# Relation one-hots of a graph kernel: transposed by TensorE from a spread copy, or made in transposed form from record rows

## The chip, the cores and the metric

The kernel runs on one core of a Trainium2 chip. The metric is the device time of one execution in microseconds. Names used below: PE is TensorE, DVE is VectorE, ACT is ScalarE, POOL is GpSimd, SP is SyncE, which here issues DMAs.

## What is computed

A layer of a relational graph network over 6250 nodes with 128 features, 200000 edges and 16 relations. `h` is the layer norm of `x` with the negative part cut off. Each edge gets a value from its source node and its relation, normalised over the edges that share both; it weighs the features of its target node; sums per relation and source node go through a matrix per relation:

```python
semb = h[src] @ tokeys.T;  oemb = h[src] @ toqueries.T;  pemb = relations[rel]
values = exp(sum(semb * pemb * oemb, axis=1) / 128)
fr = src + 6250 * rel
values = values / segment_sum(values, fr)[fr]
output = segment_sum(values[:, None] * h[dst], fr).reshape(16, 6250, 128)
weights = einsum('rb,bij->rij', comps, bases_w)
out = x + relu(einsum('rij,rnj->ni', weights, output))
```

## The kernel before

The nodes are cut into NB = 49 buckets of P = 128. **The first stage** (to about 400 us) makes two things. For each node and relation it writes the message row, `h` times the relation's matrix, to a table `Z` in device memory; and it sorts the edges by the bucket of their source node into a stream of records. A record packs the source's place in its bucket (7 bits), the relation (4 bits) and the row of `Z` that its message stands in.

**The second stage** runs once per bucket `b`. A bucket has at most G = 36 rows of 128 records. Its steps, by engine:

- SP (`bucket`, L329): joins the two halves of a bucket's stream, loads its 36 rows of records into `RL[par]` (36 partitions, one row each; `par` is the parity of `b`), and stores the finished nodes of an earlier bucket (`store_out`).
- PE `turn_records` (L1259) transposes `RL` so that records lie across partitions; DVE `records` (L732) copies that to `RI`, `gather_index` (L771) makes the rows of `Z` in `IDX`.
- POOL `gather` (L481) issues an indirect DMA for each tile of a bucket but the first (30 to 35 of them): 128 rows of `Z` into `Gbuf[par]`, by a column of `IDX` in SBUF. It waits for `idx` (the index), `acc` and `shared` (the buffer was read two buckets ago).
- DVE `tables` (L740) makes one-hots of every record: `OHN` over its 128 places and `OHR` over its 16 relations, by comparing with an iota that lies in PSUM (`iotaP`). A record outside the bucket's range gets a relation above 15 and so an empty one-hot.
- PE `tables` (L1269) counts records per place and relation from both. DVE `own_counts`, PE `sum_counts` and DVE `weights` (L792) turn the counts and the values into a table of weights `BD`.
- ACT `spread_relations` (L1075) copies `OHR` four times over into `ORD`; PE `tables` transposes it in 18 pieces of 128x128 (L1286, two rows of records each) into three PSUM banks (`TPB`); ACT `bucket` copies these to `ORT` (L1101). `ORT` is the one-hot of relations with records along the free axis.
- PE `lookups` (L1300) multiplies `ORT` with `BD` and so has each record's weight for each place; DVE `weighted_onehot` (L818) multiplies by `OHN` into `OW`.
- PE `aggregate` (L1312) sums the gathered rows by `OW` into the bucket's output, when the gathers have landed; DVE `finish` (L829) adds `x`. ACT `shared_tile` (L1082) copies one gathered tile to the next bucket, also when the gathers have landed.

Each engine has its own program; `stepb(b)` of PE runs `turn_records(b+1)`, `tables(b)`, `sum_counts(b)`, `aggregate(b-1)`, `lookups(b)`, and `stepb(b)` of DVE runs `records(b+1)`, `gather_index(b+1)`, `own_counts(b)`, `weights(b)`, `tables(b+1)`, `finish(b-1)`, `weighted_onehot(b)`. Between engines there are counted semaphores: `oht` counts ACT's pieces of `ORT`, `tp` PE's transposes, `lk` the lookups, `ow` the weighted one-hots.

Of the kernel before, what the change touches and what calls it, by code (L numbers as in the profile page):

```python
# [8 lines left out]
F32 = mybir.dt.float32  # L9
# [23 lines left out]
def program(nc, x, src, dst, rel, tokeys, toqueries, relations, comps, bases_w, out):  # L33
# [40 lines left out]
    with ExitStack() as ctx:  # L74
# [3 lines left out]
        def sem(name):  # L78
# [118 lines left out]
        ORD = sb("ORD", [P, G, 4, R], BF16)  # L197
# [4 lines left out]
        O = [sb(f"O{p}", [P, EMB], F32) for p in range(2)]  # L202

# [15 lines left out]
            g_sum_mm g_added g_out g_stored""".split()  # L219
# [34 lines left out]
        TPB = (5, 6, 7)  # L254
# [19 lines left out]
        def _(sp):  # L274
# [42 lines left out]
            with sp.If(bad < 1):  # L317
# [11 lines left out]
                def bucket(b, par, rl_total):  # L329
                    if dyn(b) or b < NB:  # L330

                        sp.wait_ge(s["join"], b * 32 + 16)
                        sp.sem_inc(s["sp_go"], 1)
                        if dyn(b) or 1 <= b < NB - 1:

                            join(b + 1, 0)
                            sp.wait_ge(s["join"], b * 32 + 32)
                            sp.sem_inc(s["sp_go"], 1)
                        if dyn(b) or b >= 2:
                            sp.wait_ge(s["rl_t"], b - 1)  # L340
                            sp.sem_inc(s["sp_go"], 1)
                        load_records(b, par)
                    if dyn(b) or b + 1 < NB:
                        sp.wait_ge(rl[par], rl_total)
                        sp.sem_inc(s["sp_go"], 1)
                        if not dyn(b) and b == 0:
                            join(1, 0)
                            sp.wait_ge(s["join"], 32)
                            sp.sem_inc(s["sp_go"], 1)
                        join(b + 1, 1)  # L350
                    if dyn(b) or b >= 2:

                        store_out(b - 2, par)
# [29 lines left out]
        def _(pool):  # L383
# [19 lines left out]
            g.iota(POSI[:], [[0, 1]], base=TOP, channel_multiplier=-STRIDE)  # L403
            g.iota(PM[:], [[P, G]], base=-P, channel_multiplier=1, allow_small_or_imprecise_dtypes=True)
# [3 lines left out]
            for t, fill in ((identf, 1.0), (ident4k, 4096.0), (ident16, 1.0), (identb, 1.0)):  # L408
# [7 lines left out]
                            pattern=[[1, NB]], channel_multiplier=-1)  # L416
            g.affine_select(out=both[:], in_=both[:], compare_op=ALU.not_equal, fill=1.0, base=0,
# [4 lines left out]
                            pattern=[[-1, NB]], channel_multiplier=1).then_inc(s["const"], 1)  # L422
            g.memset(marks, float(SENT)).then_inc(s["marks_sb"], 1)
# [99 lines left out]
        def _(dve):  # L523
# [207 lines left out]
            with dve.If(bad < 1):  # L731
# [8 lines left out]
                def tables(b, par):  # L740
# [21 lines left out]
                    if dyn(b) or b >= 2:  # L762

                        dve.wait_ge(s["ow"], b * 9 - 9)
                        dve.wait_ge(s["ord"], b - 1)
# [3 lines left out]
                        .then_inc(s["ohn"], 1)  # L769

# [66 lines left out]
                def stepb(b, par, o_total, turn):  # L837
                    stored["o"] = o_total
                    if dyn(b) or b + 1 < NB:
                        records(b + 1)  # L840
                        gather_index(b + 1, turn)
                    if dyn(b) or b < NB:
                        own_counts(b)
                        weights(b, par)
                    if dyn(b) or b + 1 < NB:
                        tables(b + 1, 1 - par)
                    if dyn(b) or 1 <= b:
                        finish(b - 1, 1 - par)
                    if dyn(b) or b < NB:
                        weighted_onehot(b, par)  # L850
# [14 lines left out]
                dve.wait_ge(s["iota_p"], 4)  # L865
# [4 lines left out]
                tables(0, 0)  # L870
                for b in range(2):
                    stepb(b, b, 0, b + 1)
# [76 lines left out]
        def _(act):  # L949
# [124 lines left out]
            with act.If(bad < 1):  # L1074
                def spread_relations(b, par):  # L1075

                    act.wait_ge(s["ohr"], b + 1)
                    if dyn(b) or b >= 1:
                        act.wait_ge(s["tp"], b)
                    a.copy(ORD[:], OHR[par][:].unsqueeze(2).broadcast_to([P, G, 4, R])).then_inc(s["ord"], 1)  # L1080

# [12 lines left out]
                def bucket(b, par):  # L1094

                    act.wait_ge(s["tp"], b + 1)
                    if dyn(b) or b >= 1:
                        act.wait_ge(s["lk"], b * 5)
                    for k in range(3):
                        n = min(8, G // 2 - 8 * k)  # L1100
                        a.copy(ORT[:, 8 * k:8 * k + n, :].rearrange("p k e -> p (k e)"),  # L1101
                               bank[TPB[k]][:, :].bitcast(BF16)[:, 0:n * P]).then_inc(s["oht"], 1)
                    if dyn(b) or b + 1 < NB:
                        spread_relations(b + 1, 1 - par)
                        shared_tile(b, par)

                spread_relations(0, 0)
# [13 lines left out]
        def _(pe):  # L1121
# [136 lines left out]
            with pe.If(bad < 1):  # L1258
# [10 lines left out]
                def tables(b, par):  # L1269
# [12 lines left out]
                    if dyn(b) or b >= 1:  # L1282
                        pe.wait_ge(s["oht"], b * 3)
                    pe.wait_ge(s["ord"], b + 1)
                    for k in range(G // 2):
                        mm = t_.transpose(bank[TPB[k // 8]][:, :].bitcast(BF16)[:, k % 8 * P:(k % 8 + 1) * P],  # L1286
                                          ORD[:, 2 * k:2 * k + 2, :, :].rearrange("p k x r -> p (k x r)"), identb[:])
                    mm.then_inc(s["tp"], 1)
# [11 lines left out]
                def lookups(b):  # L1300
                    pe.wait_ge(s["oht"], b * 3 + 3)
# [104 lines left out]
```

## Time and profile before

| | us |
|---|---|
| median of 3 runs | 2394.21 (2393.59 to 2394.29) |
| the profiled execution | 2393.87 |
| its span, first to last instruction | 2392.2 |
| busy: POOL | 1648.2 (69%) |
| busy: DVE | 1364.3 (57%) |
| busy: PE | 1309.1 (55%) |
| busy: ACT | 461.5 (19%) |

Busy time is an average over two stages. The first is a pipeline of PE, ACT and DVE; the second, from the first gather at 421.9 us on, is where the change lies. The rows that follow give the start and the length of instructions; "idle before" in square brackets is how long an engine sat still ahead of one, and what ended that.

### The profile page before, as it was taken

To read this page: it belongs to the slowest core of one execution; us is meant where nothing else is said; L and a number is where in the kernel's file an instruction comes from. 1 tells how busy PE (TensorE), PEld (TensorE's weight loads), DVE (VectorE), ACT (ScalarE), POOL (GpSimd) and SP (SyncE) were. 2 spreads that over 40 slices of the span, in tenths; PEclk is the share of its full clock that TensorE was granted. 3 is DMA by queue.
4 is the path that set the end of the run, shared out by engine and by line. 5 is a ranking of instruction groups with operands and counts; after the bars stand their busy time and mean duration, and the time that the engine had idled before them with its cause. 6 is when DMAs were issued, how large, how long until landed. Compare 5 with 4: busy or idle time off the path is not lost.

```text
span 2392.2 us, 32426 instructions
## 1 busy us (share of the span) xinstructions
PE 1309.1 (55%) x9121; PEld 981.1 (41%) x9122; DVE 1364.3 (57%) x2385; ACT 461.5 (19%) x918; POOL 1648.2 (69%) x1804
## 2 busy tenths in 40 slices
PE   3999996445454545454545454544444444544454
PEld 2676764334343434343434343434343434343434
DVE  7999997755554454555454545454545454545451
ACT  4666663101010101010101010101010101010100
POOL 3444443777777777777777777777777777777776
PEclk8999998667676667666666676776667676667676
DMA  6444442122121111111111111111111121111112
GB/s 159 148 162 152 157 156 96 52 57 57 55 56 55 55 56 56 56 56 56 56 55 55 55 56 56 56 56 55 56 54 57 55 57 55 57 55 56 54 55 47
DMA packets 99825, 170.47 MB, mean 71 GB/s; under 512 B 32491, under 2 KB 48612, under 8 KB 99575
## 3 DMA queue, kind: packets, MB, share of 16 engines
q0 software_dynamic: 51776, 104.48, 15.5%
q1 hardware_dynamic: 47672, 65.57, 8.1%
q10 hardware_dynamic: 352, 0.14, 0.0%
q8 instruction: 10, 0.16, 0.0%
q14 instruction: 15, 0.12, 0.0%
HBM read 112.24 MB, written 59.59 MB: 72 GB/s over the span
## 4 chain that ended last, share of the span: by engine, by line
POOL 60%; issue 20%; PE 14%; POOLq 1%; DMA 1%; DVE 0%; SPq 0%; ACT 0%; ACTq 0%; DVEq 0%
POOL arena L492 60%; PE bank L1199 7%; PE bank L1184 3%; PE bank L1152 1%; POOLq L483 1%; DMA bucket_streams<-REC,IDXW 1%; PE bank L1191 1%; PE bank L1165 0%; PE bank L1192 0%; PE bank L1174 0%; POOLq L496 0%; PE bank L1210 0%; PE bank L1319 0%; DMA arena<-Z_messages,IDX 0%; PE bank L1211 0%
## 5 line engine op out<-in xcount | busy, mean ns | idle before, releaser
L492 POOL DMA_INDIRECT arena<-Z_messages,IDX x1568 | 1481.0, 944 | 486.9 <-issue 477.6
L1319 PE MATMUL bank<-arena 128*128 128x128 f32 x3528 | 511.3, 318 | 625.7 <-DMA arena<-Z_messages,IDX 624.3
L1319 PEld LDWEIGHTS bank<-arena 128*128 128x128 f32 x3528 | 502.5, 233 | 636.0 <-issue 620.5
L833 DVE SCALAR_TENSOR_TENSOR O<-bank,X 128x128 f32<-128x128 f32 x49 | 14.3, 291 | 581.4 <-PE bank L1319 581.4
L1091 ACT COPY arena<-arena 128x128 f32 x48 | 14.3, 298 | 1680.1 <-DMA arena<-Z_messages,IDX 1680.1
L825 DVE TENSOR_TENSOR arena<-stage,bank 128x512 f32<-128x512 bf16 x441 | 267.9, 680 | 0.9 <-PE bank L1307 0.6
L768 DVE TENSOR_TENSOR stage<-bank,NLF 128x4608 bf16<-128x4608 f32 x49 | 242.4, 4947 | 0.0
L1307 PE MATMUL bank<-pay_all 128*128 128x256 bf16 x882 | 136.3, 283 | 113.4 <-DVE arena L825 108.6
L1276 PE MATMUL bank<-stage,OHR 128*128 128x512 bf16 (+1 forms) x441 | 191.9, 603 | 3.5 <-DVE arena L825 3.4
L453 POOL DMA_INDIRECT bucket_streams<-REC,IDXW x50 | 54.0, 1080 | 201.3 <-ACT REC L1022 190.3
L1199 PE MATMUL bank<-WT,HT 128*128 128x512 f32 x392 | 185.6, 613 | 0.0
L784 DVE TENSOR_TENSOR pay_all<-bank,T 128x512 f32<-128x512 f32 x98 | 63.1, 686 | 163.8 <-PE bank L1276 163.8
L1307 PEld LDWEIGHTS bank<-pay_all 128*128 128x128 bf16 x882 | 75.1, 99 | 161.7 <-DVE arena L825 150.1
L1034 ACT COPY stage<-bank 128x512 f32<-128x512 f32 x196 | 114.7, 585 | 36.2 <-PE bank L1199 35.1
L1101 ACT COPY pay_all<-bank 128x1024 bf16<-128x1024 bf16 x147 | 107.7, 805 | 14.5 <-PE bank L1286 12.2
L1080 ACT COPY ORD<-OHR 128x2304 bf16<-128x2304 bf16 x49 | 104.5, 2132 | 27.5 <-DVE OHR L766 27.5
L1276 PEld LDWEIGHTS bank<-stage,OHR 128*128 128x128 bf16 (+1 forms) x441 | 56.5, 138 | 125.8 <-issue 120.0
L1267 PE MATMUL bank<-identf,RL 36*128 36x36 f32 x49 | 14.1, 288 | 165.6 <-DMA RL<-bucket_streams 165.5
L1199 PEld LDWEIGHTS bank<-WT,HT 128*128 128x128 f32 x392 | 64.5, 190 | 82.6 <-ACT stage L1034 59.2
L1297 PE MATMUL bank<-identf,VR 128*128 128x128 f32 x98 | 26.8, 362 | 121.1 <-DVE CX L790 121.1
L790 DVE TENSOR_REDUCE CX<-pay_all 128x128 f32<-128x1024 f32 x49 | 91.4, 1866 | 0.0
L1267 PEld LDWEIGHTS bank<-identf,RL 36*128 36x128 f32 x49 | 8.7, 177 | 181.9 <-issue 181.9
(211 smaller groups left out, 1706.2 us busy)
## 6 DMA issues: line engine op xcount, KB each, us to landing
Z_messages<-stage SPq DMA_DIRECT2D x192, 256.0 KB
arena<-Z_messages,IDX POOLq DMA_INDIRECT x1568, 2.5
X<-in_x SPq DMA_DIRECT2D x4, 768.0 KB, 13.2
out<-O SPq DMA_DIRECT2D x48, 64.0 KB
bucket_streams<-bucket_streams SPq DMA_DIRECT2D x97, 18.0 KB
arena<-in_L_gnn_bases_w SPq DMA_DIRECT2D x1, 1024.0 KB, 15.5
bucket_streams<-arena SPq DMA_DIRECT2D x1, 882.0 KB
RL<-bucket_streams SPq DMA_DIRECT2D x49, 18.0 KB
```

The lines of the kernel that those rows point to most:

```text
L492: g.indirect_dma_start(Gbuf[par][:, k, :], None, Z, bass.IndirectOffsetOnAxis(IDX[turn][:, k:k + 1], 0))\
L768: v.tensor_tensor(OHN[par], over_b(iotaP, G), over_t(NLF[:], P), ALU.is_equal)\
L790: v.tensor_reduce(CX[:], own8.rearrange("p t n -> p n t"), AX.X, ALU.add).then_inc(s["cx"], 1)
L825: v.tensor_tensor(OW[:, n:n + 4, :], OHN[par][:, n:n + 4, :], bank[LKB[k % 2][h]][:, :].rearrange("p (t n) -> p t n", t=4), ALU.mult)\
L1034: a.copy(ZS[par][:, k * 512:(k + 1) * 512], bank[4 + k % 2][:, :]).then_inc(s["z_sb"], 1)
L1080: a.copy(ORD[:], OHR[par][:].unsqueeze(2).broadcast_to([P, G, 4, R])).then_inc(s["ord"], 1)
L1101: a.copy(ORT[:, 8 * k:8 * k + n, :].rearrange("p k e -> p (k e)"), bank[TPB[k]][:, :].bitcast(BF16)[:, 0:n * P]).then_inc(s["oht"], 1)
L1184: mm = t_.matmul(DM[:, h * NS:(h + 1) * NS], OHS[par][:, t, :], PAY[par][:, t, :, :].rearrange("p x b -> p (x b)"), start=(t % HC == 0), s ...
L1199: t_.matmul(bank[4 + k % 2][:, :], HT[par][:], WT[:, 4 * k:4 * k + 4, :].rearrange("p r i -> p (r i)"), start=True, stop=True).then_inc(s[ ...
L1276: mm = t_.matmul(bank[k % 2][0:n * R, :], OHR[par][:, k // 2 * 8:k // 2 * 8 + n, :].rearrange("p k r -> p (k r)"), OHN[par][:, 4 * k:4 * k ...
L1307: mm = t_.matmul(bank[LKB[k % 2][m // 2]][:, m % 2 * 2 * P:(m % 2 + 1) * 2 * P], ORT[:, 4 * k + m, :], BD[:].rearrange("p t n -> p (t n)") ...
L1319: return t_.matmul(bank[2][:, 0:EMB], OW[:, k, :], Gbuf[par][:, k, :], start=start, stop=stop)
```

## The change

The transposed one-hots `ORT` are no longer transposed from `OHR`. DVE's new `relation_rows` works on the record rows as they lie in `RL` (36 partitions, 128 records each). It copies them to integers, takes out the relation, adds 16 for each side on which a record lies outside the bucket's range, and has in `ROWR` one number per record. The last operation spreads it: `RHS[k, m, e]` is `ROWR[k, e]` where row `k` belongs to pair `m` of rows (`k` is 2m or 2m+1), else 0, by a product with the mask `PAIR`. Five PE matmuls with the selector `SEL` (1 where the parity of row `k` is that of the half of the partitions) put the relation number of each record on 64 partitions, in five pieces of up to four pairs, in banks 5, 6, 7, 5, 6. ACT makes the one-hot: the square of (number less the partition's relation) into `SQ`, then 1 less that, cut off at 0, into `ORT`. `spread_relations`, `ORD` and the transposes go. `SQ` and the scratch rows lie in tiles that the second stage left unused.

```diff
+        RLI = HT[0][0:G, :].bitcast(I32)
+        INVR = HT[1][0:G, :]
+        RELR = PR[0][0:G, :].bitcast(I32)
+        ROWR = PR[1][0:G, :]
+        SQ = WT[:].rearrange("p r i -> p (r i)")[:, 0:G // 4 * P].bitcast(BF16)
...
-        TPB = (5, 6, 7)
+        TPB = (5, 6, 7, 5, 6)
+        PAIRS = [range(4 * c, min(4 * c + 4, G // 2)) for c in range(5)]
...
                         if dyn(b) or b >= 2:
                             sp.wait_ge(s["rl_t"], b - 1)
+                            sp.wait_ge(s["row"], b * 5 - 9)
...
+            g.iota(PMR[:], [[1, P]], base=-P, channel_multiplier=P, allow_small_or_imprecise_dtypes=True)
+            g.memset(PAIR[:], 1.0)
...
+            g.affine_select(out=PAIR[:], in_=PAIR[:], compare_op=ALU.is_ge, fill=0.0, base=0,
+                            pattern=[[-2, G // 2]], channel_multiplier=1)
...
+            g.affine_select(out=PAIR[:], in_=PAIR[:], compare_op=ALU.is_ge, fill=0.0, base=1,
+                            pattern=[[2, G // 2]], channel_multiplier=-1).then_inc(s["mask"], 1)
...
+                def relation_rows(b, par):
+
+                    dve.wait_ge(s["rl_t"], b + 1)
+                    if dyn(b) or b >= 1:
+                        dve.wait_ge(s["rhs"], b)
+                    v.tensor_copy(RLI, RL[par][:, :]).then_inc(s["row"], 1)
+                    v.tensor_scalar(INVR, PMR[:], LOHI[0:G, bass.ds(b, 1)], None, ALU.is_lt).then_inc(s["row"], 1)
+                    dve.wait_ge(s["row"], b * 5 + 1)
+                    v.tensor_scalar(RELR, RLI, 7, R - 1, ALU.logical_shift_right, ALU.bitwise_and).then_inc(s["row"], 1)
+                    dve.wait_ge(s["row"], b * 5 + 2)
+                    v.scalar_tensor_tensor(out=INVR, in0=PMR[:], scalar=LOHI[0:G, bass.ds(b + NB, 1)], in1=INVR,
+                                           op0=ALU.is_ge, op1=ALU.add).then_inc(s["row"], 1)
+                    dve.wait_ge(s["row"], b * 5 + 4)
+                    v.scalar_tensor_tensor(out=ROWR, in0=INVR, scalar=float(R), in1=RELR, op0=ALU.mult, op1=ALU.add)\
+                        .then_inc(s["row"], 1)
+                    dve.wait_ge(s["row"], b * 5 + 5)
+                    if dyn(b) or b >= 1:
+                        dve.wait_ge(s["tp"], b * 5)
+                    v.tensor_tensor(RHS[:], over_b(ROWR, G // 2), over_t(PAIR[:], P), ALU.mult).then_inc(s["rhs"], 1)
...
                         tables(b + 1, 1 - par)
+                        relation_rows(b + 1, 1 - par)
                     if dyn(b) or 1 <= b:
                         finish(b - 1, 1 - par)
...
+                v.tensor_scalar(QI[:, 1:2], QI[:, 0:1], R - 1, None, ALU.bitwise_and).then_inc(s["masks"], 1)
+                v.memset(RCOL[:, 1:2], 1.0).then_inc(s["iota_p"], 1)
+                v.tensor_copy(SEL[:, P // 2:P], PARI[0:G, 1:2].broadcast_to([G, P // 2])).then_inc(s["iota_p"], 1)
+                v.tensor_scalar(SEL[:, 0:P // 2], PARI[0:G, 1:2].broadcast_to([G, P // 2]), 0.0, None, ALU.is_equal)\
+                    .then_inc(s["iota_p"], 1)
+                dve.wait_ge(s["masks"], 3)
+                v.tensor_scalar(RCOL[:, 0:1], QI[:, 1:2], -1.0, None, ALU.mult).then_inc(s["iota_p"], 1)
...
-                    act.wait_ge(s["tp"], b + 1)
+                    if dyn(b) or b >= 1:
+                        act.wait_ge(s["ort"], b)
+                    for c, m in enumerate(PAIRS):
+                        act.wait_ge(s["tp"], b * 5 + c + 1)
+                        a.activation(SQ[:, m[0] * P:(m[-1] + 1) * P], bank[TPB[c]][:, 0:len(m) * P], ACT.Square,
+                                     bias=RCOL[:, 0:1]).then_inc(s["oht"], 1)
+                    act.wait_ge(s["oht"], b * 5 + 5)
                     if dyn(b) or b >= 1:
                         act.wait_ge(s["lk"], b * 5)
...
+                    a.activation(ORT[:].rearrange("p k e -> p (k e)"), SQ, ACT.Relu, bias=RCOL[:, 1:2], scale=-1.0)\
+                        .then_inc(s["ort"], 1)
...
-                        pe.wait_ge(s["oht"], b * 3)
-                    pe.wait_ge(s["ord"], b + 1)
-                    for k in range(G // 2):
...
+                        pe.wait_ge(s["oht"], b * 5)
+                    pe.wait_ge(s["rhs"], b + 1)
+                    for c, m in enumerate(PAIRS):
+                        if c >= 3:
+                            pe.wait_ge(s["oht"], b * 5 + c - 2)
+                        t_.matmul(bank[TPB[c]][:, 0:len(m) * P], SEL[:], RHS[:, m[0]:m[-1] + 1, :].rearrange("k m e -> k (m e)"),
+                                  start=True, stop=True).then_inc(s["tp"], 1)
```

On DVE in the loop, between the two one-hots of `tables` and `finish`, there stand before (OHR, OHN by their tiles; O is the output of `finish`):

```order
L766 TENSOR_TENSOR OHR<-bank,RRF 128x576
L768 TENSOR_TENSOR stage<-bank,NLF 128x4608
L833 ISA
L833 SCALAR_TENSOR_TENSOR O<-bank,X 128x128
L822 REGISTER_ALU
```

and now, with HT and PR the scratch rows (line numbers are those of the changed kernel):

```order
L785 TENSOR_TENSOR stage<-bank,NLF 128x4608
L793 CAST HT<-RL 36x128
L794 TENSOR_SCALAR HT<-PMR,LOHI 36x128
L795 ISA
L796 TENSOR_SCALAR PR<-HT 36x128
L797 REGISTER_ALU
L798 SCALAR_TENSOR_TENSOR HT<-PMR,LOHI,HT 36x128
L800 REGISTER_ALU
L801 SCALAR_TENSOR_TENSOR PR<-HT,PR 36x128
L803 REGISTER_ALU
L806 TENSOR_TENSOR RHS<-PR,PAIR 36x2304
L870 ISA
```

Six DVE operations have come in ahead of `finish`, the last of them over 2304 columns with both inputs in SBUF. On PE, `tables` and `sum_counts` (L1297, L1298) and the start of `aggregate` (L1319) stood like this, with the semaphores that each waits for:

```order
L1276 MATMUL bank<-stage,OHR 64x512
L1286 MATMUL bank<-identb,ORD 128x128 [waits s_ord,s_oht]
L1286 MATMUL bank<-identb,ORD 128x128 x17
L1297 MATMUL bank<-identf,VR 128x128 [waits s_ri,s_vr,s_cx,s_v]
L1298 MATMUL bank<-CX,RS 128x128
```

and stand now:

```order
L1318 MATMUL bank<-stage,OHR 64x512
L1330 MATMUL bank<-RHS,SEL 128x512 [waits s_rhs,s_oht]
L1330 MATMUL bank<-RHS,SEL 128x512 x2
L1330 MATMUL bank<-RHS,SEL 128x512 [waits s_oht]
L1330 MATMUL bank<-RHS,SEL 128x256 [waits s_oht]
L1340 MATMUL bank<-identf,VR 128x128 [waits s_ri,s_vr,s_cx,s_v]
L1341 MATMUL bank<-CX,RS 128x128
L1356 TENSOR_LOAD ROWI
L1356 ISA x2
L1362 MATMUL bank<-arena 128x128 [waits s_ow,s_gat0]
```

The last two selector matmuls now wait for ACT's first two squares, ahead of `sum_counts`. ACT's own order in the loop is now `shared_tile` of the bucket before, the squares, the rectifier.

## Rows read from the trace of the kernel before

**Rows 1.** The page: span, chain of work by engine, ScalarE's PSUM copy (busy, mean ns).

```profile
span 2392.2 us, 32426 instructions
...
POOL 60%; issue 20%; PE 14%; POOLq 1%; DMA 1%; DVE 0%; SPq 0%; ACT 0%; ACTq 0%; DVEq 0%
...
L1034 ACT COPY stage<-bank 128x512 f32<-128x512 f32 x196 | 114.7, 585 | 36.2 <-PE bank L1199 35.1
```

**Rows 2.** The gather line: count, ns min/median/max, first and last start us.

```profile
L492 POOL DMA_INDIRECT arena<-Z_messages,IDX x1568: 940/944/1038, 421.9 to 2379.5; - x196
```

**Rows 3.** Timeline of one bucket: start us, us, engine, line, operation, idle before.

```profile
1010.60 0.76 PE L1297 MATMUL bank<-identf,VR 128*128 128x128 f32 x2 [2.73 <-DVE CX L790]
...
1011.83 0.29 DVE L799 TENSOR_SCALAR WC<-bank 128x128 f32<-128x128 f32 x1 [1.58 <-PE bank L1298]
...
1016.65 0.18 DVE L745 TENSOR_SCALAR NLI<-RI 128x36 int32<-128x36 int32 x1
...
1018.83 4.95 DVE L768 TENSOR_TENSOR stage<-bank,NLF 128x4608 bf16<-128x4608 f32 x1
1019.38 0.94 POOL L492 DMA_INDIRECT arena<-Z_messages,IDX  x1 [0.30 <-issue]
...
1023.32 0.30 ACT L1091 COPY arena<-arena 128x128 f32 x1 [35.33 <-DMA arena<-Z_messages,IDX]
1023.53 2.19 ACT L1101 COPY pay_all<-bank 128x1024 bf16<-128x1024 bf16 x3
...
1025.60 2.13 ACT L1080 COPY ORD<-OHR 128x2304 bf16<-128x2304 bf16 x1
...
1033.64 0.29 DVE L833 SCALAR_TENSOR_TENSOR O<-bank,X 128x128 f32<-128x128 f32 x1 [9.87 <-PE bank L1319]
1033.87 5.47 DVE L825 TENSOR_TENSOR arena<-stage,bank 128x512 f32<-128x512 bf16 x9
...
1041.38 0.29 PE L1267 MATMUL bank<-identf,RL 36*128 36x36 f32 x1 [3.17 <-DMA RL<-bucket_streams]
...
1041.67 4.16 PE L1276 MATMUL bank<-stage,OHR 128*128 128x512 bf16 x9
```

**Rows 4.** Timeline, two places where a gather and a `weights` subtraction meet.

```profile
613.11 0.29 DVE L806 TENSOR_TENSOR WC<-WC,W 128x128 f32<-128x128 f32 x1
613.17 1.04 POOL L492 DMA_INDIRECT arena<-Z_messages,IDX  x1 [0.30 <-issue]
...
614.52 0.94 POOL L492 DMA_INDIRECT arena<-Z_messages,IDX  x1 [0.30 <-issue]
...
1331.44 0.36 DVE L804 TENSOR_TENSOR WC<-WC,W 128x128 f32<-128x128 f32 x1
...
1331.47 0.94 POOL L492 DMA_INDIRECT arena<-Z_messages,IDX  x1 [0.30 <-issue]
```

**Rows 5.** Timeline of the first stage, VectorE beside POOL's scatter and copy.

```profile
87.47 1.04 POOL L453 DMA_INDIRECT bucket_streams<-REC,IDXW  x1 [3.80 <-ACT REC L1022]
...
88.02 1.09 DVE L563 TENSOR_TENSOR OHB<-iotaB,q 125x1600 f16<-125x1600 f16 x1
...
89.52 0.18 POOL L442 CAST IDXW<-POS 100x1 int32 x1
...
103.46 0.99 DVE L619 TENSOR_TENSOR M<-OHB,BT 125x1600 f16<-125x1600 f16 x1 [0.39 <-ACT BT L1000]
...
103.47 1.02 POOL L442 CAST IDXW<-POS 100x1 int32 x1
```

**Rows 6.** Timeline: start of PE, first records on DVE, the last two aggregates on PE.

```profile
10.37 0.45 PE L1125 MATMUL bank<-identf,wload 128*128 128x128 f32 x1 [10.37 <-DMA rload<-in_L_gnn_comps]
...
420.54 0.20 DVE L738 CAST RI<-bank 128x36 int32<-128x36 f32 x1 [8.99 <-PE bank L1267]
...
2344.71 9.86 PE L1319 MATMUL bank<-arena 128*128 128x128 f32 x72 [16.54 <-DMA arena<-Z_messages,IDX]
...
2382.80 5.92 PE L1319 MATMUL bank<-arena 128*128 128x128 f32 x26 [5.73 <-DMA arena<-Z_messages,IDX]
```

More of the change, by code:

```diff
@@ L196, in program @@
         VR = sb("VR", [P, 8, R], F32)
-        ORD = sb("ORD", [P, G, 4, R], BF16)
+        RHS = sb("RHS", [G, G // 2, P], BF16)
+        PMR = sb("PMR", [G, P], F32)
+        PAIR = sb("PAIR", [G, G // 2], F32)
+        SEL = sb("SEL", [G, P], BF16)
+        RCOL = sb("RCOL", [P, 2], F32)
         RS = sb("RS", [P, 8, R], F32)
@@ L218, in program @@
             g_edges g_prep g_mask g_cnt_mm g_counted g_idx g_rows g_turn_mm g_turned g_lk g_own g_msg
-            g_sum_mm g_added g_out g_stored""".split()
+            row rhs ort mask g_sum_mm g_added g_out g_stored""".split()
         s = {n: sem("s_" + n) for n in names}
@@ L764, in tables @@
                         dve.wait_ge(s["ow"], b * 9 - 9)
-                        dve.wait_ge(s["ord"], b - 1)
                     v.tensor_tensor(OHR[par][:], over_b(iotaP[:, 0:R], G), over_t(RRF[:], R), ALU.is_equal)\
@@ L864, in _ @@
                 v.tensor_tensor(X3[:], T8[:, 0:3], T8[:, 4:7], ALU.add).then_inc(s["iota_p"], 1)
-                dve.wait_ge(s["iota_p"], 4)
+                v.tensor_scalar(QI[:, 1:2], QI[:, 0:1], R - 1, None, ALU.bitwise_and).then_inc(s["masks"], 1)
[5 more added lines that the diff above has]
+                v.tensor_scalar(RCOL[:, 0:1], QI[:, 1:2], -1.0, None, ALU.mult).then_inc(s["iota_p"], 1)
+                dve.wait_ge(s["mask"], 1)
+                dve.wait_ge(s["iota_p"], 8)
                 dve.wait_ge(s["x3"], 1)
@@ L870, in _ @@
                 tables(0, 0)
+                relation_rows(0, 0)
                 for b in range(2):
@@ L1074, in _ @@
             with act.If(bad < 1):
[L1075 to L1080, printed above, removed]
                 def shared_tile(b, par):
@@ L1094, in bucket @@
                 def bucket(b, par):
-                    act.wait_ge(s["tp"], b + 1)
+                    if dyn(b) or b >= 1:
[5 more added lines that the diff above has]
+                    act.wait_ge(s["oht"], b * 5 + 5)
                     if dyn(b) or b >= 1:
                         act.wait_ge(s["lk"], b * 5)
[L1099 to L1102, printed above, removed]
+                    a.activation(ORT[:].rearrange("p k e -> p (k e)"), SQ, ACT.Relu, bias=RCOL[:, 1:2], scale=-1.0)\
+                        .then_inc(s["ort"], 1)
                     if dyn(b) or b + 1 < NB:
-                        spread_relations(b + 1, 1 - par)
                         shared_tile(b, par)
-                spread_relations(0, 0)
                 bucket(0, 0)
@@ L1300, in lookups @@
                 def lookups(b):
-                    pe.wait_ge(s["oht"], b * 3 + 3)
+                    pe.wait_ge(s["ort"], b + 1)
                     pe.wait_ge(s["bd"], b * 2 + 2)
```

3 lines of the change are left out of this document (removed).

## The prediction, written before the changed kernel was run

> **What bounds the kernel now.** I read the chain of work that ended last first. GpSimd (POOL) has 60% of it and "issue" 20%; TensorE has 14%, VectorE and ScalarE round to nothing [rows 1]. Then the gather line by itself: 1568 indirect DMAs, 49 buckets of 32, the first at 421.9 us and the last at 2379.5, each 940 to 1038 ns and half of them within 944 [rows 2]. So one starts every (2379.5 - 421.9) / 1567 = 1.249 us: 0.94 of work and a gap of 0.30 whose releaser is "issue" [rows 3]. In the second stage POOL waits for nobody, and the other engines run in its shade: per bucket of 32 x 1.249 = 39.98 us VectorE sat 9.87 us before its `finish` alone [rows 3]. Whatever the change does on TensorE, ScalarE and VectorE therefore costs nothing as long as (a) their loop stays under 40 us, and (b) it does not make a gather itself longer. Whatever it saves there gains nothing either. (a) and (b) are the whole question.
>
> **(a) The loop beside the gathers.** The change brings in a wait that crosses engines. The fourth selector matmul needs bank 5 back, so it waits for the first square; ScalarE makes that only behind `shared_tile` of the bucket before, and this waits for the last gather of that bucket to land. Behind the waiting matmul on TensorE are queued `sum_counts` and `aggregate`; behind those, on VectorE, `weights`. So what ran at 1010 to 1017 us in the trace moves behind the landing at 1023.32. I count from that landing, with the durations of [rows 3] where not said otherwise. The first square starts at +0.21, as the copy did (1023.53). It takes about 0.59, as ScalarE's copy of 128x512 from PSUM [rows 1]. The fifth matmul follows the second square at +1.4 and takes 0.46 (4.16 / 9). From the first matmul of `sum_counts` to `weights` it is 1.23 (1010.60 to 1011.83): +3.0. `weights` takes 4.82 (to 1016.65): +7.9. The next `tables` takes 7.13 (to 1023.78): +15.0. Then comes the new `relation_rows`: five small operations of 0.29 to 0.35 with hand-overs between them, estimated at 1.75, and the wide product, 2.55 (below): +19.3. From `finish` over the store, the join and the load of records to TensorE's next turn it is 7.74 (1033.64 to 1041.38): +27.0. The turn and the nine count matmuls take 4.45: +31.5; three selector matmuls 1.4: +32.9. The next landing comes at +39.98. Some 7 us are left, so the loop stays hidden. The other way round the loop, through the weighted one-hots (5.47 behind `finish`), comes to +25.1 and is shorter. `aggregate` (10 us, from +3) ends at +13, before `finish` can run at +19, and POOL needs it only when the gathers of the next bucket but one begin, at about +37.5. ScalarE loses the 2.13 us spread and three copies, gains five squares and one rectifier over 2304 columns: it idles most of the bucket either way. SP's new wait is for VectorE's read of the records two buckets back, which lies ahead of the `finish` that SP has already waited for. Cost of (a): nothing, and 7 us of reserve per bucket.
>
> **Setup and end.** Five more small VectorE operations (some 1.2 us with their hand-overs) stand before the loop, where VectorE sat 8.99 us until the first records were turned; four more POOL operations at the start (under 1 us) end long before TensorE's first matmul, which waits until 10.37 us for a load [rows 6]. At the end 26 matmuls took 5.92 us, 0.228 each, where the 72 of the bucket before took 9.86, 0.137 each [rows 6]: the two rates belong to two levels of the granted clock. If the new order left the faster one, 2.4 us would be gained. I take zero.
>
> **(b) What the new VectorE work does to a gather.** This decides it. In the trace the long gathers are not spread at random. The `weights` subtraction L806 (two inputs in SBUF, 128x128) ran 613.11 to 613.40; the gather that began at 613.17 took 1.04 instead of 0.94, and the next one 0.94 again [rows 4]. Read as a lock, the gather came to its access 0.13 us after its start (613.30) and was held 0.10 until the subtraction ended. The counterpart: at 1331.44 a subtraction began, a gather at 1331.47 reached its access only 0.16 after the subtraction's start; the gather kept its 0.94 and the subtraction took 0.36 [rows 4]. So the hold begins between 0.16 and 0.19 us after the operation's start; I take 0.17. The first stage shows that a hold lasts as long as the VectorE operation: POOL's copy of window indices takes 0.18, but 1.02 when it falls on the 0.99 us product L619, whose inputs both lie in SBUF [rows 5]. And operations with one input in PSUM hold nobody: during 4.95 us of L768 (iota from PSUM) gathers run at 0.94 [rows 3]. All long VectorE operations of the second stage are of that sort; those with two SBUF inputs are some 0.3 us short.
>
> The change adds a long one. `RHS = ROWR x PAIR` reads both inputs from SBUF, 2304 columns in f32. Its price from the two ends: 0.29 at 128 columns [rows 4] and 4.95 at 4608 [rows 3], 1.04 ns a column, so 0.29 + 2176 x 1.04 ns = 2.55 us. It holds from 0.17 to 2.55, for 2.38 us. That is more than the 1.249 us between gathers, so wherever it falls one gather runs into it. The first access lies 0 to 1.25 us into the hold, so the gather waits 2.38 down to 1.13 us, 1.76 in the middle. POOL never idles, so each wait moves everything behind it: 49 executions (one ahead of the loop, 48 in it) make 55 to 117 us, 86 in the middle. The offset from a landing to the product (about 16.7 us) is known to half a microsecond at best, mostly by TensorE's clock, which is too coarse to choose a phase within 1.25; so I take the middle. Two of the small new operations have two SBUF inputs as well: each 0.35 long meets a gather in 0.18 / 1.25 of the cases and holds it 0.09, together about 1 us in all; at most 49 x 2 x 0.18 = 18 if every one met, nothing if none. I take 2 with the cast of the records.
>
> The Trainium skill, "SBUF — State Buffer", section "SBUF: two separate sides", calls the port pair that VectorE and GpSimd share an exclusive lock, taken by a VectorE operation with two SBUF inputs against a GpSimd operation that reads SBUF. By that rule the trace agrees, except that the hold begins 0.17 us late.
>
> **Sum.** The profiled execution took 2393.87 us (span 2392.2), 0.3 below the median of 2394.21. 2393.9 + 86 + 2 = 2482, 3.7% slower.
>
> **Rivals.** *No hold* (ends on the other side): the gather's access slips past this operation, because it covers only 36 partitions, or reads its second input once per 128 columns. Then (a) alone counts: 2394, or 2391.5 with the faster clock at the end. Against it: in the trace nothing with two SBUF inputs let a gather through once it was 0.19 us old; for it: no such operation on 36 partitions stands in the second stage for longer than 0.3 us. It decides from the point where a gather during the product shows 0.94. 10%.
> *Everything stops*: not one access but the whole gather needs the port. Then each product costs its whole hold, 49 x 2.38 = 117, with the 2 above 2513. Against it: the scatter that began at 87.47 ran on to its end at 88.51, while L563, both inputs in SBUF, had been at work since 88.02; it took 1.04, nothing more [rows 5]. 6%. The Trainium skill, same page and section, describes GpSimd locked out and unable to write descriptors while VectorE holds the pair.
> *The loop takes over*: my 32.9 us is short by more than 9, so that TensorE, ScalarE and VectorE pass the new period of 39.98 + 1.8. At 44 us a bucket it would be 2394 + 49 x 4 = 2590. Nothing in the rows is that far off. 4%.
>
> **How the numbers follow.** The hold between its ends has 80%; its own span is 2394 + 55 to 2394 + 117 + 4, so 2449 to 2515, and "everything stops" falls inside. The range 2446 to 2516 leaves out no hold and the loop. A measurement of this kernel tells about 0.2%, 4.8 us, from no change: slower 0.90, same 0.09, faster 0.01.
>
> **What would show it.** In the trace after: the gather line's longest duration between 2.0 and 3.4 us instead of 1.04, with about 49 gathers above 2 us and the rest at 0.94; POOL's busy time up by some 88 us, its number of gathers unchanged; TensorE's selector matmuls four and five at the landing of the bucket before; POOL's releasers still "issue". The prediction is wrong if gathers stay at 0.94 (no hold), if all long ones are at 3.3 (everything stops), or if POOL shows waits for `acc`, `shared` or `idx` (the loop).

## The result, and the profile after

The changed kernel takes 2467.51 us (median; 2463.55 to 2471.74), the kernel before beside it 2394.03 (2392.18 to 2395.02): a ratio of 1.0308, 95% interval 1.0297 to 1.0319. Slower, as forecast, and 14.5 us below the forecast's centre of 2482. The profiled span went from 2392.2 to 2465.0, by 72.8.

The page of the changed kernel, the lines that answer to [rows 1], then the groups of the gather, of the selector matmuls and of the first operation of `weights`:

```profile
span 2465.0 us, 31933 instructions
...
POOL 56%; issue 20%; PE 14%; DVE 3%; DMA 3%; POOLq 1%; SPq 1%; ACT 0%; DVEq 0%; ACTq 0%
...
L510 POOL DMA_INDIRECT arena<-Z_messages,IDX x1568 | 1552.2, 990 | 486.9 <-issue 474.8
...
L1330 PE MATMUL bank<-RHS,SEL 36*128 36x512 bf16 (+1 forms) x245 | 99.2, 481 | 520.3 <-ACT WT L1140 520.3
...
L836 DVE TENSOR_SCALAR WC<-bank 128x128 f32<-128x128 f32 x49 | 14.3, 291 | 504.2 <-PE bank L1341 504.2
...
L1081 ACT COPY stage<-bank 128x512 f32<-128x512 f32 x196 | 114.8, 586 | 36.3 <-PE bank L1241 35.4
```

The gather line by itself answers to [rows 2]:

```profile
L510 POOL DMA_INDIRECT arena<-Z_messages,IDX x1568: 940/944/3322, 424.6 to 2453.4; - x196
...
  issue: 474.8, 1558
  DVE IDX L813: 12.1, 10
```

As many gathers as before and the same median of 944 ns, but the longest takes 3322 instead of 1038, and their releaser is still "issue": POOL is not kept waiting, it works longer. From these rows the whole difference of the spans can be placed. From the first gather's start to the last one's it is 2028.8 us against 1957.6, so +71.2; the first gather starts 2.7 later; and from the last one to the end of the span it is 11.6 against 12.7, so -1.1. Together 72.8.

One bucket of the changed kernel, the answer to [rows 3]:

```profile
1009.72 0.30 ACT L1131 COPY arena<-arena 128x128 f32 x1 [34.80 <-DMA arena<-Z_messages,IDX]
1010.13 2.79 ACT L1140 ACTIVATE WT<-bank,RCOL 128x512 bf16<-128x512 f32 x5
...
1010.88 0.97 PE L1330 MATMUL bank<-RHS,SEL 36*128 36x512 bf16 x2 [10.31 <-ACT WT L1140]
...
1013.03 0.29 DVE L836 TENSOR_SCALAR WC<-bank 128x128 f32<-128x128 f32 x1 [9.64 <-PE bank L1341]
...
1020.09 4.95 DVE L785 TENSOR_TENSOR stage<-bank,NLF 128x4608 bf16<-128x4608 f32 x1
...
1026.17 2.55 DVE L806 TENSOR_TENSOR RHS<-PR,PAIR 36x2304 bf16<-36x2304 f32 x1
1028.65 0.28 DVE L870 SCALAR_TENSOR_TENSOR O<-bank,X 128x128 f32<-128x128 f32 x1
...
1036.44 0.29 PE L1309 MATMUL bank<-identf,RL 36*128 36x36 f32 x1 [3.25 <-DMA RL<-bucket_streams]
...
1040.58 0.82 PE L1330 MATMUL bank<-RHS,SEL 36*128 36x512 bf16 x3
...
1051.27 0.30 ACT L1131 COPY arena<-arena 128x128 f32 x1 [36.10 <-DMA arena<-Z_messages,IDX]
...
1052.21 0.97 PE L1330 MATMUL bank<-RHS,SEL 36*128 36x512 bf16 x2 [10.82 <-ACT WT L1140]
```

Selector matmuls four and five now stand behind the landing, as the second wait on a square says, and `weights` behind them. The loop counted from the landing at 1009.72 is through at 1041.40, +31.7; then TensorE sits 10.82 us until the next landing's squares. That idle time is the reserve.

What makes gathers longer, at two places, the answer to [rows 4]:

```profile
528.53 2.55 DVE L806 TENSOR_TENSOR RHS<-PR,PAIR 36x2304 bf16<-36x2304 f32 x1
528.58 3.32 POOL L510 DMA_INDIRECT arena<-Z_messages,IDX  x1 [0.30 <-issue]
...
985.76 2.60 DVE L806 TENSOR_TENSOR RHS<-PR,PAIR 36x2304 bf16<-36x2304 f32 x1
...
985.77 0.94 POOL L510 DMA_INDIRECT arena<-Z_messages,IDX  x1 [0.30 <-issue]
987.02 2.16 POOL L510 DMA_INDIRECT arena<-Z_messages,IDX  x1 [0.30 <-issue]
```

The gather of 528.58 comes to its access 0.18 us after the product's start and gets it when the product ends, 2.38 late (the 0.13 us from a gather's start to its access is the prediction's estimate). The one of 985.77 comes 0.14 after it, goes through with 0.94, and the product takes 2.60 for it; the next gather is the one held, by 1.22. All 49 products show one held gather each, from 1.21 to 2.38 us, 70.5 in all, 1.44 on average.

Start and end, which stand for [rows 5, 6]: in the timeline of the changed kernel ScalarE's first records (`REC`), POOL's first scatter, which writes them out, and TensorE's last aggregate; then the records and the scatter in the kernel before.

```profile
71.48 0.24 ACT L1069 ACTIVATE REC<-bank 100x80 f32<-100x80 f32 x1
...
75.86 1.24 POOL L471 DMA_INDIRECT bucket_streams<-REC,IDXW  x1 [10.97 <-issue]
...
2456.83 4.79 PE L1362 MATMUL bank<-arena 128*128 128x128 f32 x26 [5.82 <-DMA arena<-Z_messages,IDX]
```

```profile
72.08 0.24 ACT L1022 ACTIVATE REC<-bank 100x80 f32<-100x80 f32 x1
...
73.43 1.60 POOL L453 DMA_INDIRECT bucket_streams<-REC,IDXW  x1 [7.93 <-issue]
```

The last 26 matmuls take 1.13 us less than the 5.92 of before, which is the -1.1 of the end. Up to the first scatter the changed kernel is 0.6 us ahead of the one before (its records are ready at 71.72 against 72.32); the scatter then comes 2.4 us later. Before, it follows its records by 1.11 us, now by 4.14. POOL's product behind the scatter is late with it, ScalarE waits 3.62 us for that product and TensorE 3.17 us for ScalarE, and the first gather starts 2.7 us later.

### The profile page after: what moved, and what is told of

Same layout as the page of the kernel before. It is cut to its first block, busy times and chain, and to the rows that moved or that the text cites. A ratio compares the mean times of both kernels' runs of the same rounds, so it can differ in the third digit from the quotient of the medians.

```text
span 2465.0 us, 31933 instructions
## 1 busy us (share of the span) xinstructions
PE 1383.3 (56%) x8484; PEld 952.8 (39%) x8485; DVE 1538.1 (62%) x2684; ACT 500.5 (20%) x1016; POOL 1719.8 (70%) x1808
## 4 chain that ended last, share of the span: by engine, by line
POOL 56%; issue 20%; PE 14%; DVE 3%; DMA 3%; POOLq 1%; SPq 1%; ACT 0%; DVEq 0%; ACTq 0%
POOL arena L510 56%; PE bank L1241 7%; PE bank L1226 3%; PE bank L1194 1%; DVE stage L785 1%; DMA arena<-Z_messages,IDX 1%; DMA bucket_streams<-REC,IDXW 1%; POOLq L501 1%; DMA bucket_streams<-bucket_streams 1%; PE bank L1233 1%; DMA RL<-bucket_streams 0%; PE bank L1207 0%; PE bank L1234 0%; PE bank L1216 0%; PE bank L1252 0%
## 5 line engine op out<-in xcount | busy, mean ns | idle before, releaser
L510 POOL DMA_INDIRECT arena<-Z_messages,IDX x1568 | 1552.2, 990 | 486.9 <-issue 474.8
L1362 PE MATMUL bank<-arena 128*128 128x128 f32 x3528 | 496.0, 312 | 10.3 <-DMA arena<-Z_messages,IDX 9.0
L1362 PEld LDWEIGHTS bank<-arena 128*128 128x128 f32 x3528 | 488.0, 227 | 18.0 <-DMA arena<-Z_messages,IDX 9.5
L1330 PE MATMUL bank<-RHS,SEL 36*128 36x512 bf16 (+1 forms) x245 | 99.2, 481 | 520.3 <-ACT WT L1140 520.3
L1350 PE MATMUL bank<-pay_all 128*128 128x256 bf16 x882 | 181.8, 350 | 326.6 <-DVE arena L862 321.8
L1131 ACT COPY arena<-arena 128x128 f32 x48 | 14.3, 298 | 1723.8 <-DMA arena<-Z_messages,IDX 1723.8
L836 DVE TENSOR_SCALAR WC<-bank 128x128 f32<-128x128 f32 x49 | 14.3, 291 | 504.2 <-PE bank L1341 504.2
L1330 PEld LDWEIGHTS bank<-RHS,SEL 36*128 36x128 bf16 x245 | 21.4, 104 | 601.4 <-ACT WT L1140 574.3
L1140 ACT ACTIVATE WT<-bank,RCOL 128x512 bf16<-128x512 f32 (+1 forms) x245 | 136.5, 648 | 32.0 <-PE bank L1330 29.3
L806 DVE TENSOR_TENSOR RHS<-PR,PAIR 36x2304 bf16<-36x2304 f32 x49 | 125.4, 2560 | 3.9 <-DVE PR L801 2.6
L1145 ACT ACTIVATE pay_all<-WT,RCOL 128x2304 bf16<-128x2304 bf16 x49 | 108.5, 2215 | 1.6
```

Of the source, the lines that this page charges most:

```text
L510: g.indirect_dma_start(Gbuf[par][:, k, :], None, Z, bass.IndirectOffsetOnAxis(IDX[turn][:, k:k + 1], 0))\
L806: v.tensor_tensor(RHS[:], over_b(ROWR, G // 2), over_t(PAIR[:], P), ALU.mult).then_inc(s["rhs"], 1)
L1140: a.activation(SQ[:, m[0] * P:(m[-1] + 1) * P], bank[TPB[c]][:, 0:len(m) * P], ACT.Square, bias=RCOL[:, 0:1]).then_inc(s["oht"], 1)
L1145: a.activation(ORT[:].rearrange("p k e -> p (k e)"), SQ, ACT.Relu, bias=RCOL[:, 1:2], scale=-1.0)\
L1330: t_.matmul(bank[TPB[c]][:, 0:len(m) * P], SEL[:], RHS[:, m[0]:m[-1] + 1, :].rearrange("k m e -> k (m e)"), start=True, stop=True).then_in ...
L1350: mm = t_.matmul(bank[LKB[k % 2][m // 2]][:, m % 2 * 2 * P:(m % 2 + 1) * 2 * P], ORT[:, 4 * k + m, :], BD[:].rearrange("p t n -> p (t n)") ...
```

## The experiments

Experiments 3 to 10 were timed once each. The eight times of the changed kernel spread over 8 us, so differences of a few us between single times carry nothing.

**1. One operand out of SBUF.** The mask is copied once into a free corner of a PSUM bank, and the product reads it there. Nothing else of the change is undone.

```diff
+        PAIRP = bank[4][0:G, P:P + G // 2]
-    v.tensor_tensor(RHS[:], over_b(ROWR, G // 2), over_t(PAIR[:], P), ALU.mult).then_inc(s["rhs"], 1)
+    v.tensor_tensor(RHS[:], over_b(ROWR, G // 2), over_t(PAIRP, P), ALU.mult).then_inc(s["rhs"], 1)
...
+    v.tensor_copy(PAIRP, PAIR[:]).then_inc(s["iota_p"], 1)
```

> The changed kernel with the mask PAIR copied once into PSUM (bank 4, beside the iota), so that the wide product has one input in SBUF and one in PSUM. All waits, all other work and the product's length stay. Theory 'hold' (a VectorE operation with two SBUF inputs keeps a gather from its index until it ends): no gather above 1.1 us any more, the time falls by about the 70 us of the 49 held gathers, to 2394 to 2398. Rival 'wait' (the selector matmuls' wait for ScalarE, and what it moves behind the landing, costs the time) and rival 'work' (4.3 us more VectorE work a bucket costs it): nothing that they name has changed, 2463 to 2472 as before.

Measured: 2398.39 us, ratio to before 1.0023 (1.0013 to 1.0033), span 2395.0. Its gather line and its product:

```profile
L511 POOL DMA_INDIRECT arena<-Z_messages,IDX x1568: 940/944/1057, 424.6 to 2382.3; - x196
```

```profile
L807 DVE TENSOR_TENSOR RHS<-PR,bank 36x2304 bf16<-36x2304 f32 x49 | 124.7, 2546 | 3.9 <-DVE PR L802 2.6
```

The product is as long as before (2546 against 2560 ns), the gathers are short again, and from the first to the last it is 1957.7 us, that of the kernel before. So the 71.2 us come from where the product reads, not from its time or from the loop. What is left, 2.8 us of the span, lies ahead of the first gather (424.6). The profile is that of the fastest of nine times; by the medians on this chip (before: 2392.94) 5.5 us are left, and only 2.8 of them are placed.

**2. The product in six pieces** of 384 columns, on the changed kernel.

```diff
-    v.tensor_tensor(RHS[:], over_b(ROWR, G // 2), over_t(PAIR[:], P), ALU.mult).then_inc(s["rhs"], 1)
+    for q in range(6):
+        v.tensor_tensor(RHS[:, 3 * q:3 * q + 3, :], over_b(ROWR, 3), over_t(PAIR[:, 3 * q:3 * q + 3], P),
+                        ALU.mult).then_inc(s["rhs"], 1)
```

> The changed kernel with the product cut into six pieces of three pairs (384 columns), both inputs still in SBUF. A piece is about 0.29 + 256 x 1.04 ns = 0.56 us long and holds for 0.39; POOL can come in between pieces. Theory 'hold until the operation ends': two or three gathers a bucket meet a piece and wait 0 to 0.39 us, 0.15 to 0.2 each, so 0.3 to 0.5 us a bucket, 15 to 25 us in all: 2409 to 2421, no gather above 1.4 us. Rival 'the sum of the hold times counts, however they are cut' (6 x 0.39 a bucket): 2394 + 113 = 2507. Rivals 'wait' and 'work': 2463 to 2472 or a little above.

Measured: 2417.58 us, ratio 1.0105 (1.0089 to 1.0122), span 2414.6.

```profile
L510 POOL DMA_INDIRECT arena<-Z_messages,IDX x1568: 940/944/1323, 426.5 to 2402.5; - x196
```

No gather waits longer than one piece of 545 ns, so a hold lasts to the end of the operation that it meets and no further. The operations together are longer (142.0 us against 125.4), and yet from the first gather to the last it is 18.4 us more than before, a quarter of the 71.2.

**3. The product twice**, the second behind the first, on the changed kernel.

```diff
+    dve.wait_ge(s["rhs"], b * 2 + 1)
+    v.tensor_tensor(RHS[:], over_b(ROWR, G // 2), over_t(PAIR[:], P), ALU.mult).then_inc(s["rhs"], 1)
```

> The changed kernel with the product done twice, the second time behind a wait for the first, into the same tile. Theory 'hold': the first holds a gather as now (1.4 us in the mean); that gather starts its access at the first one's end, 2.55, and the next access comes 1.25 later, at 3.80, in the middle of the second product (about 2.65 to 5.2), and waits until its end, 1.4 us more: 49 x 1.4 = 69, 2530 to 2545, about 98 gathers above 2 us. Rival 'wait': 2.6 us more in the loop, with 10 us to spare: 2467. Rival 'everything stops': 2467 + 49 x 2.4 = 2585.

Measured: 2562.20 us (before beside it 2394.28), span 2560.5, 17 us above my range. The gather's group, and one pair of products:

```profile
L510 POOL DMA_INDIRECT arena<-Z_messages,IDX x1568 | 1643.2, 1048 | 486.8 <-issue 476.7 <-DVE IDX L815 10.1
```

```profile
493.11 2.55 DVE L806 TENSOR_TENSOR RHS<-PR,PAIR 36x2304 bf16<-36x2304 f32 x1
...
493.88 2.60 POOL L510 DMA_INDIRECT arena<-Z_messages,IDX  x1 [0.30 <-issue]
...
495.69 2.55 DVE L808 TENSOR_TENSOR RHS<-PR,PAIR 36x2304 bf16<-36x2304 f32 x1
496.79 2.28 POOL L510 DMA_INDIRECT arena<-Z_messages,IDX  x1 [0.30 <-issue]
```

The mechanism holds, the price was short at one place. The second product always holds 1.33: the first one's end releases a gather, which works another 0.8, and after a gap of 0.30 the next one starts 1.10 into the second product. That is 49 x 1.33 = 65, close to what I had put down. But the first products now average 1.91 instead of 1.44 (94 in all), since they meet the gathers at another place. I had left them as they were.

**4 and 5. The product alone, on the kernel before.** An extra product of 36x2304, whose output nobody reads, behind `tables`; once with both inputs in SBUF, once with the first input in PSUM.

```diff
+    v.tensor_tensor(DUM, over_b(identf[0:G, :], G // 2), over_t(upto16[0:G, 0:G // 2], P), ALU.mult)
```

```diff
+    v.tensor_tensor(DUM, over_b(iotaP[0:G, :], G // 2), over_t(upto16[0:G, 0:G // 2], P), ALU.mult)
```

> The kernel before, with its transposes and its waits, and one more VectorE product a bucket at the place where relation_rows would stand: 36x2304, f32 from two SBUF tiles, its output read by nobody. It has the disputed operation alone. Theory 'hold': 49 gathers of 2.1 to 3.3 us, 55 to 117 us more, 2449 to 2511. Rivals 'wait' and 'work': VectorE idles 9.9 us a bucket there, so 2394.

> The same addition to the kernel before, but the product's first input is the iota in PSUM. Same length on VectorE, same place. Theory 'hold': 2394, gathers as before. 'Everything that VectorE does more costs time': as the run with two SBUF inputs.

Measured: 2477.57 us with both in SBUF, 2392.0 with one in PSUM (spans 2475.9 and 2390.3). The gather lines, first of the one, then of the other:

```profile
L493 POOL DMA_INDIRECT arena<-Z_messages,IDX x1568: 940/944/3117, 422.2 to 2463.3; - x196
```

```profile
L493 POOL DMA_INDIRECT arena<-Z_messages,IDX x1568: 940/944/1065, 421.3 to 2379.2; - x196
```

The loss comes with this operation alone, without ScalarE's squares, the selector matmuls or the moved waits. Here it is 83.5 us of gather time (1564.5 against 1481.0), 1.70 a product. The Trainium skill, "SBUF — State Buffer", section "SBUF: two separate sides", names VectorE operations with two SBUF inputs among those that take the shared ports from a GpSimd operation that reads SBUF; experiments 1, 4 and 5 agree, 1057 and 1065 ns for the longest gather against 3322 and 3117. It also has whichever starts first keep the ports for its whole instruction; the row at 985.77 differs. There a gather that got its access ran its 0.94 us beside the product, which took 0.05 longer and no more. And where the prediction cites the same section of the Trainium skill for a GpSimd that cannot write descriptors, that section speaks of a VectorE operation in a two-port mode, such as an f32 copy; beside this product the gather that had its index ran on to its end.

**6. The product 0.6 us later**, behind a copy of 36x512 from PSUM that takes 0.68 us, on the changed kernel.

```diff
+    v.tensor_copy(SCR[:], over_b(iotaP[0:G, :], 4)).then_inc(s["scr"], 1)
     v.tensor_tensor(RHS[:], over_b(ROWR, G // 2), over_t(PAIR[:], P), ALU.mult).then_inc(s["rhs"], 1)
```

> The changed kernel with one more VectorE copy ahead of the product, 36x512 with its input in PSUM, which holds nobody and puts the product about 0.6 us later. In the profile of the changed kernel the product starts 16.05 to 16.48 us after the landing of the bucket before, and the last gather before it started 0.2 us before that landing, so the product falls at few places between two gathers: 29 of 49 gathers wait 1.2 to 1.35 us. Theory 'the phase is set by the landing, the rest of the hold by the clock of the gathers': 0.6 us later the same gathers wait 1.77 to 2.24, 93 us in place of 70: 2485 to 2495. Rival 'the wait is what it is at any phase (mean of the ends)': 2467 within 5.

Measured: 2497.12 us, span 2495.3, 2 us above the range for the time. The gather's group:

```profile
L511 POOL DMA_INDIRECT arena<-Z_messages,IDX x1568 | 1580.3, 1008 | 487.2 <-issue 476.7 <-DVE IDX L816 10.5
```

An operation that holds nobody, while VectorE is not what bounds the kernel, costs another 28 us of gather time. The holds now average 1.96, and all but one of the 49 lie at 1.72 to 1.84 or at 2.25 to 2.26, close to the two places that were expected. The phase, which is where between two gathers the product starts, is a cause of its own, and it is not drawn anew in each bucket.

**7 and 8. How much reserve the loop has.** The version of experiment 1 with two, and with seven, operations of 36x1792 behind the product, one input in PSUM, 2.04 us each with the hand-over.

```diff
+    for q in range(2):
+        v.tensor_tensor(SCR, over_b(iotaP[0:G, :], 14), over_t(NLF[0:G, 0:14], P), ALU.is_equal).then_inc(s["scr"], 1)
```

> The changed kernel with the mask in PSUM (no hold) and 2 more VectorE operations behind the product, 36x1792, inputs from PSUM and a 16-bit tile, about 4.2 us in all, output read by nobody. By the profile of the changed kernel TensorE waits some 10.8 us a bucket for the first square after its three selector matmuls, at a period 1.6 us longer than without holds, so about 9 us are to spare: hidden, the same time as with the mask in PSUM alone. Rival 'the loop is close to the end already': up to 49 x 4.2 = 206 us more.

> As the run with two extra operations, but with 7 of them, about 14.8 us. If 9 us are to spare the loop passes the gathers by 5 to 6 us a bucket: 2640 to 2700, with POOL waiting for acc. If the loop does not matter at all: 2395.

Measured: 2397.4 and 2713.79 us (spans 2395.6 and 2712.0). The selector matmuls and what ended their waits, in experiment 1, with two, then with seven, where the gather's group stands ahead and the seven of one bucket behind:

```profile
L1332 PE MATMUL bank<-RHS,SEL 36*128 36x512 bf16 (+1 forms) x245 | 101.8, 493 | 445.9 <-ACT WT L1142 445.9
```

```profile
L1337 PE MATMUL bank<-RHS,SEL 36*128 36x512 bf16 (+1 forms) x245 | 97.9, 475 | 250.8 <-ACT WT L1147 250.8
```

```profile
L512 POOL DMA_INDIRECT arena<-Z_messages,IDX x1568 | 1480.9, 944 | 790.3 <-issue 705.3 <-ACT arena L1138 72.8 <-DVE IDX L819 12.2
...
L1337 PE MATMUL bank<-RHS,SEL 36*128 36x512 bf16 (+1 forms) x245 | 89.4, 442 | 17.6 <-ACT WT L1147 17.6
```

```profile
2610.54 14.31 DVE L811 TENSOR_TENSOR WT<-bank,NLF 36x1792 bf16<-36x1792 f32 x7
```

Two operations cost nothing and take 4.0 us a bucket from TensorE's wait (445.9 in experiment 1 to 250.8, by 49). Seven exceed it: POOL's waits grow by 303 us, of which the profile puts 73 down to ScalarE's copy of the shared tile and the rest to "issue", and a bucket is (2712.0 - 2395.0) / 49 = 6.5 us longer, 14 us above my range in all. The seven take 14.3 us, so 7.8 of them were hidden.

**9 and 10. The four POOL operations, on the kernel before**, their results unread: at the start, where the change has them, then behind the two memsets of the arena, where POOL idles.

```diff
+    g.iota(PMR[:], [[1, P]], base=-P, channel_multiplier=P, allow_small_or_imprecise_dtypes=True)
+    g.memset(PAIR[:], 1.0)
...
+    g.affine_select(out=PAIR[:], in_=PAIR[:], compare_op=ALU.is_ge, fill=0.0, base=0,
+                    pattern=[[-2, G // 2]], channel_multiplier=1)
...
+    g.affine_select(out=PAIR[:], in_=PAIR[:], compare_op=ALU.is_ge, fill=0.0, base=1,
+                    pattern=[[2, G // 2]], channel_multiplier=-1).then_inc(s["mask"], 1)
```

> The kernel before with the change's four POOL operations at the start (PMR by iota, PAIR by memset and two selections), whose results nobody reads; nothing else of the change. Theory A, these operations are what makes POOL's first scatter, and with it the first gather, come late: first scatter at about 75.9 us instead of 73.43, first gather 424 to 425 us instead of 421.9, span 2394.5 to 2395.5. Theory B, the lateness is that of the changed program as a whole, not of these four: first scatter 73 to 74.5, first gather 421 to 422.5, span 2391 to 2393.

> As the run before it, but the four POOL operations stand behind the two memsets of the arena, in POOL's idle time at about 40 us, instead of at the start. Theory A, the place counts (at the start they push the selections and the memset that SP's first stores wait for back by half a microsecond): first scatter at 73 to 74 us, first gather 421 to 422.5, span 2391 to 2393. Theory B, the number of instructions ahead of the first scatter counts, wherever they stand: first scatter again at about 76 us, first gather 424 to 428, span 2394.5 to 2398.

Measured: spans 2397.5 and 2398.2 (2399.24 and 2400.07 us). The first scatter, at the start, then later:

```profile
76.15 1.22 POOL L461 DMA_INDIRECT bucket_streams<-REC,IDXW  x1 [10.90 <-issue]
```

```profile
76.57 1.22 POOL L463 DMA_INDIRECT bucket_streams<-REC,IDXW  x1 [12.85 <-issue]
```

Both late, so it is not the place of the four that counts. The spans lie 2.0 and 0.2 us above what I gave: in these two the first gather starts at 427.7 and 426.8. TensorE, which stopped 3.2 us behind POOL's late product as in the changed kernel, comes back at a granted clock of 0.50 and 0.55 (its next four matmuls of 128x512 take 3.78 and 3.42); in the changed kernel it came back at 1.00 (1.98). The first gather starts at 424.6 to 428.1 in the nine profiled programs that have the four operations, and at 421.3 to 422.4 in the four that do not.

**11. Mask in PSUM, and nothing new on POOL.** As experiment 1, but the four POOL operations (two of them in the diff) are gone, and VectorE makes `PMR` and the mask ahead of the loop.

```diff
-    g.iota(PMR[:], [[1, P]], base=-P, channel_multiplier=P, allow_small_or_imprecise_dtypes=True)
-    g.memset(PAIR[:], 1.0)
...
+    v.tensor_scalar(PCOL[:], QI[0:G, 0:1], float(P), float(-P), ALU.mult, ALU.add).then_inc(s["mask"], 1)
+    v.tensor_tensor(PAIRP, identf[0:G, 0:G:2], identf[0:G, 1:G:2], ALU.add).then_inc(s["iota_p"], 1)
+    v.tensor_scalar(PMR[:], iotaP[0:G, :], PCOL[:], None, ALU.add).then_inc(s["iota_p"], 1)
```

> The changed kernel with the mask in PSUM, and with PMR and PAIR made by three VectorE operations ahead of the loop (from the identity, the partition index and the iota in PSUM), so that POOL's four operations at the start are gone. If they are what is left of the loss: first scatter at 73 to 74.5 us, first gather 421 to 422.5, no gather above 1.1 us, span 2391 to 2394, the ratio to the kernel before 0.999 to 1.001. If the changed program as a whole makes the scatter late: as the version with the mask in PSUM alone, first gather 424.6, span 2395, ratio 1.002.

Measured: 2395.68 us (2394.86 to 2397.32), before on the same chip 2396.16: ratio 1.0000 (0.9991 to 1.0009). The first scatter, and the gather line:

```profile
74.06 1.22 POOL L466 DMA_INDIRECT bucket_streams<-REC,IDXW  x1 [9.81 <-issue]
```

```profile
L505 POOL DMA_INDIRECT arena<-Z_messages,IDX x1568: 940/945/1041, 422.4 to 2382.8; - x196
```

With both causes gone, the change costs and gains nothing. Its span of 2395.0 is not held against the 2392.2 of the first profile; on its own chip the kernel before has spans of 2392.5 to 2395.3. No version beats the kernel before: the work that the change saves lies beside the gathers.

## Why the prediction came out as it did

**What bounds the kernel** was read rightly: experiment 11 has the new arrangement on TensorE, ScalarE and VectorE at the time of before.

**(a), the loop: right.** +31.7 against the 32.9 counted; the single steps are near (`weights` at +3.3 instead of +3.0, the product at +16.5 instead of about +16.7, the turn at +26.7 instead of +27.0). The reserve is 7.8 us by experiment 8, and 9.9 by the bucket shown, of which 1.7 come from its held gather; I said 7.

**(b), the mechanism: right; one size off.** The product's 2.55 us, the hold that begins 0.14 to 0.18 us after its start and lasts to its end, one held gather a product and the 49 gathers above 2 us with a longest of 3.3 all came as worked out. The rivals fall: no product let all gathers through (no hold), the mean is 1.44 and not 2.38, and the gather of 985.77 ran on beside the product (everything stops), and the loop kept its reserve.

The step that failed is "too coarse to choose a phase within 1.25; so I take the middle": a mean wait of 1.76, 86 us, where it is 1.44 and 70.5. The phase is not spread over the period. A landing is seen 0.14 to 0.29 us after a gather's start (46 of 47 buckets), which fits that the last gather of the bucket sets it; the product follows the landing after 16.05 to 16.48 us (45 of 47). Thirteen periods are 16.24. So 47 of the 49 products start between 0.05 before and 0.47 after a gather's start, mostly such that this gather is through and the next one waits 1.2 to 1.65; only three met the full 2.38. Shifted by 0.6 (experiment 6) the same product costs 1.96, on the kernel before 1.70. The three phases average 1.70, near the middle that I took, and that the changed kernel has the cheapest of them is luck. My offset of 16.7 was 0.2 to 0.6 us too long, and by experiment 6 a shift of that size is worth up to half a microsecond a product.

**The 2 us for small operations** came to at most 0.7 (71.2 less 70.5), and to 0.1 in experiment 1, which has them too (1957.7 less 1957.6).

**Setup: missed.** I put the four POOL operations at nothing, since they "end long before TensorE's first matmul". They do (6.72 us), but POOL's first scatter, 69 us later, starts 2.4 us later for them, and the first gather 2.7. Experiments 9 to 11 show that it comes and goes with the four and does not hang on where they stand ahead of the scatter. All thirteen profiles agree: the scatter follows its records by 1.10 to 1.11 us in the four programs without these operations and by 3.9 to 4.2 in the nine with them. Why, is not shown; the profile puts the wait down to "issue". One thing beside it in the trace: a single packet of the DMA queue `q14 instruction` comes 0.8 to 1.2 us behind the scatter's start in those four (at 74.25 to 74.5 in the kernel before), and 2.0 to 2.6 us ahead of it in those nine (at 73.5 to 73.75 in the changed kernel). That the scatter waits there for a piece of POOL's program would fit; no run tests it.

**End: -1.1**, of the 2.4 that I named and did not take. The granted clock over the last 26 matmuls was 0.50 before and 0.65 after. The two rates that I compared were not one of each level: over the 72 it was 0.83, a mix.

The account: predicted +88; 15.5 less for the phase, 1.3 less for the small ones, 2.7 more at the start, 1.1 less at the end, gives the 72.8 between the spans.

## What to carry to other kernels

Where GpSimd issues indirect DMAs without a pause, a VectorE operation with two SBUF inputs costs the time from the first index read that falls on it to its end: look for one operand that can stand in PSUM, and failing that split it. If the two run at fixed distances, the price depends on their phase and can move by a third with any small edit, so bound it by both ends and shift it by experiment before a variant is judged. Count what is added at a program's start against the first thing that its engine does later, not only against the engine that waits first.

## What was not expected of the hardware

- Less than a twentieth of a microsecond decides whether a gather is held: with its access 0.14 us into the product it goes through (985.77), at 0.18 it waits 2.38 us (528.58).
- After a hold nothing is lost beyond the wait: 3.32 is 2.38 and 0.94, and the next gather follows after the usual 0.30.
- Four short POOL operations at 3 to 7 us, or at 38 to 39 us, put off the first scatter: it comes at 75.8 to 76.6 us with them and at 72.8 to 74.1 without.
